# Turned counts by transposing DMAs in a graph convolution, and an edge loop with half-height attribute products

## The diff under test

In the convolution the turned tiles are no longer made by TensorE and VectorE. SyncE loads each tile twice: as it is, for the degrees, and through a transposing DMA that writes the turned blocks, into four buffers; the first loads are issued in the block before. In the edge loop the attribute weights are kept once in each half of the partitions, and each tile's product with them runs over its own 64 partitions; the two halves of a pair write different banks of `p_pre`, whose order of tiles is changed for it. The fp32 one-hot for the sums becomes a copy of the bf16 one by ScalarE. The gathers' wait for sums, before their third tile, is gone.

```diff
-            rowsT = [sb(f"g_rowsT{q}", [P, NT, P], F16, ctx) for q in range(2)]
+            rowsT = [sb(f"g_rowsT{q}", [P, NT, P], F16, ctx) for q in range(4)]
...
+            rowsT_in = [sem(f"g_rowsT_in{q}") for q in range(4)]
+
+            def load_rows(sp, t, q):
+                sp.dma_start(rows[q][:], by_src[bass.ds(t * P, P), :]).then_inc(rows_in[q], 16)
+
+            def load_turned(sp, t, q):
+                sp.dma_start_transpose(rowsT[q][:], by_src[bass.ds(t * P, P), :]).then_inc(rowsT_in[q], 16)
...
+                    for t in range(2):
+                        load_rows(sp, t, t)
+                    for t in range(4):
+                        load_turned(sp, t, t)
...
                 def source_tiles(engine, work):
 
-                    with engine.Fori(0, NT // 2) as i:
-                        for q in range(2):
-                            work(i * 2 + q, q, i)
+                    with engine.Fori(0, NT // 4) as i:
+                        for q in range(4):
+                            work(i * 4 + q, q, i)
 
                 @block.sync
                 def _(sp):
-                    def load(t, q, i):
-
-                        sp.wait_ge(blocks, t * 5 + 5)
-                        sp.nop().then_inc(waits_passed, 1)
+                    def load_over(t, q):
                         sp.wait_ge(counted, t + 1)
                         sp.nop().then_inc(waits_passed, 1)
-                        sp.dma_start(rows[q][:], by_src[bass.ds(t * P, P), :]).then_inc(rows_in[q], 16)
-
-                    source_tiles(sp, load)
-                    load(NT - 1, 0, 0)
+                        load_rows(sp, t, q % 2)
+                        sp.wait_ge(conv_ready, t - 3)
+                        sp.nop().then_inc(waits_passed, 1)
+                        load_turned(sp, t, q)
+
+                    for t in (2, 3):
+                        sp.wait_ge(counted, t + 1)
+                        load_rows(sp, t, t % 2)
+                    with sp.Fori(1, NT // 4) as i:
+                        for q in range(4):
+                            load_over(i * 4 + q, q)
+                    load_over(NT - 1, 0)
 
                 @block.tensor
                 def _(pe):
-                    pe.nop().then_inc(blocks, 10)
-
-                    def turn(t, q, b):
-
-                        pe.wait_ge(blocks_out, t * 5 + b + 1)
-                        for k in range(5):
-                            m = nc.tensor.transpose(p_block[(b + q) % 2][:, k, :], rows[q][:, (b * 5 + k) * P:(b * 5 + k + 1) * P], ident16[:])
-                        m.then_inc(blocks, 1)
-
-                    def convolve(q, b):
-                        for k in range(b * 5, b * 5 + 5):
-                            m = nc.tensor.matmul(p_conv[q][:].rearrange("p n d -> p (n d)"), rowsT[q][:, k, :],
+                    def work(t, q, i):
+                        pe.wait_ge(rowsT_in[q], i * 16 + 16)
+                        pe.wait_ge(x_added, t + 1)
+                        for k in range(NT):
+                            m = nc.tensor.matmul(p_conv[q % 2][:].rearrange("p n d -> p (n d)"), rowsT[q][:, k, :],
                                                  hw_parts[:, k].rearrange("p n d -> p (n d)"), start=(k == 0), stop=(k == NT - 1))
-                        return m
-
-                    def work(t, q, i):
-
-                        ahead = not (isinstance(t, int) and t == NT - 1)
-                        if ahead:
-                            pe.wait_ge(rows_in[1 - q], (i + q) * 16 + 16)
-                        pe.wait_ge(blocks_out, t * 5 + 7)
-
-                        pe.wait_ge(x_added, t + 1)
-                        for b in range(5):
-                            if ahead:
-                                turn(t + 1, 1 - q, b)
-                            m = convolve(q, b)
                         m.then_inc(conv_ready, 1)
 
-                    pe.wait_ge(rows_in[0], 16)
-                    for b in range(5):
-                        turn(0, 0, b)
                     source_tiles(pe, work)
-                    work(NT - 1, 0, 0)
+                    work(NT - 1, 0, NT // 4)
 
                 @block.scalar
                 def _(act):
                     act.nop().then_inc(counted, 2)
 
-                    def count_row(t, q, i):
-                        act.wait_ge(rows_in[q], i * 16 + 16)
+                    def count_row(t, q, n):
+                        act.wait_ge(rows_in[q], n * 16 + 16)
                         act.wait_ge(counted, t + 2)
                         nc.scalar.activation(row_copy[:], rows[q][:], ACT.Copy, accum_out=column(degsrc, t)).then_inc(counted, 1)
...
-                    def take(t, q):
-                        for b in range(5):
-                            dve.wait_ge(blocks, t * 5 + b + 11)
-                            nc.vector.tensor_copy(rowsT[q][:, b * 5:b * 5 + 5, :], p_block[(b + q) % 2][:]).then_inc(blocks_out, 1)
...
-                        take(t + 1, 1 - q)
-                        finish(t, q)
+                        finish(t, q % 2)
...
-                attr_w = sb("attr_w", [P, 2, D], F32, inner)
+                attr_w = sb("attr_w", [P, D], F32, inner)
...
-                            sp.wait_ge(w_zero, 2)
-                            sp.dma_start(attr_w[0:ED, 0, :], a["m_W1T"][2 * D:]).then_inc(m_in, 16)
-                            sp.dma_start(attr_w[ED:, 1, :], a["m_W1T"][2 * D:]).then_inc(m_in, 16)
+                            for half in range(2):
+                                sp.dma_start(attr_w[half * ED:(half + 1) * ED, :], a["m_W1T"][2 * D:]).then_inc(m_in, 16)
...
-                p_pre = [ps(f"p_pre{q}", [P, 4, D], F32, inner) for q in range(2)]
+                p_pre = [ps(f"p_pre{q}", [P, 2, 2, D], F32, inner) for q in range(2)]
...
-                                if u == 2 and not isinstance(g, int):
-                                    pool.wait_ge(sums_ready, g * 2 - 3)
-                                    pool.nop().then_inc(waits_passed, 1)
                                 nc.gpsimd.indirect_dma_start(
                                     col_rows[q][:, u, :], None, col_dram,
                                     bass.IndirectOffsetOnAxis(ap=idx[q][:, u:u + 1].bitcast(U32), axis=0)).then_inc(rows_in[q], 16)
...
-                                nc.tensor.matmul(p_pre[q][:, 2 * v:2 * v + 2, :].rearrange("p u d -> p (u d)"), attrT[q][:, v, :],
-                                                 attr_w[:].rearrange("p k d -> p (k d)"), start=True, stop=False)
-                                for u in (2 * v, 2 * v + 1):
-                                    for n in range(3):
-                                        r = nc.tensor.matmul(p_pre[q][:, u, :], hotT[q][:, u, :],
-                                                             row_parts[:, bass.ds(tiles[u], 1), n, :].rearrange("p o d -> p (o d)"),
-                                                             start=False, stop=(u % 2 == 1 and n == 2))
+                                for half in range(2):
+                                    own = slice(half * ED, (half + 1) * ED)
+                                    nc.tensor.matmul(p_pre[q][:, half, v, :], attrT[q][own, v, :], attr_w[own, :],
+                                                     start=(v == 0), stop=False, skip_group_check=True)
+                            for u in range(4):
+                                for n in range(3):
+                                    r = nc.tensor.matmul(p_pre[q][:, u % 2, u // 2, :], hotT[q][:, u, :],
+                                                         row_parts[:, bass.ds(tiles[u], 1), n, :].rearrange("p o d -> p (o d)"),
+                                                         start=False, stop=(u >= 2 and n == 2), skip_group_check=True)
                             r.then_inc(pre_done, 1)
...
+                        def widen_hot(g, q):
+                            act.wait_ge(turn_hot_ready, g + 1)
+                            if not (isinstance(g, int) and g < 2):
+                                act.wait_ge(sums_ready, g * 2 - 2)
+                            nc.scalar.copy(sum_hot[q][:], turn_hot[q][:]).then_inc(sum_hot_ready, 1)
+
                         def pair_of(i, slot, n):
                             finish(i * 2, 0)
+                            widen_hot(i * 2 + 1, 1)
                             prepare(i * 2 + 2, 0, i + 1, slot, n)
                             finish(i * 2 + 1, 1)
+                            widen_hot(i * 2 + 2, 0)
                             prepare(i * 2 + 3, 1, i + 1, slot + 1, n)
...
-                        def choose_again(q, u):
-                            return TS(sum_hot[q][:, u, :], iota_row[:], local[q][:, u:u + 1], None, ALU.is_equal)
+                        def banked(ap):
+                            return ap[:].rearrange("p (v h) d -> p h v d", h=2)
 
                         def sum_parts(g, q, i):
```

(47 more changed lines are left out.)

## The program it belongs to

```python
# third layer (x normalized before)
h = x @ W + b
agg = jax.ops.segment_sum(h[col], row, num_segments=n)
deg = jax.ops.segment_sum(jnp.ones((edge_index.shape[1],), dtype=h.dtype), row, num_segments=n)
inv_deg = jnp.where(deg > 0, 1.0 / jnp.where(deg > 0, deg, 1.0), 0.0)
return agg * inv_deg[:, None]
...
# fourth layer: edge_attr has 64 columns
edge_in = jnp.concatenate([h[row], h[col], edge_attr], axis=-1)
msg = jax.nn.relu(edge_in @ W1.T + b1) @ W2.T + b2
agg = jax.ops.segment_sum(msg, row, num_segments=h.shape[0])
```

## Baseline

| | us |
|---|---|
| median of 3 runs | 4188.31 (4181.5 to 4195.95) |
| profiled execution, its own time | 4191.61 |
| its span | 4189.9 |

### One profiled run, no edit

One profiled execution on the slowest core, in us unless ns is written; L12 is line 12 of the kernel. 1 busy time (PEld: TensorE's weight loads), 2 busy tenths in 40 slices (PEclk: granted clock), 3 DMA queues, 4 the chain that ended last, 5 costly groups with the idle time before them and its releaser, 6 DMA issues. The chain is left out here.

```text
span 4189.9 us, 64487 instructions
## 1 busy us (share of the span) xinstructions
PE 3384.0 (81%) x15864; PEld 2247.7 (54%) x15865; DVE 2459.1 (59%) x7777; ACT 1058.5 (25%) x2561; POOL 2138.2 (51%) x1868
## 2 busy tenths in 40 slices
PE   6376777777787887767989898988697788888878
PEld 4144555555555565554555555554455555555544
DVE  8756777777777777774121312132555566666668
ACT  0121222222222222224131313131444332232222
POOL 0356877888888888701635363620000455555510
PEclk9887777777777777788999998999798999999989
DMA  6258565565555565614535353532131333333320
GB/s 254 49 136 286 130 139 131 133 139 133 139 132 140 135 137 130 127 11 123 177 109 167 120 186 107 173 113 78 43 120 63 96 99 97 98 99 99 98 55 22
DMA packets 490926, 505.23 MB, mean 121 GB/s; under 512 B 225547, under 2 KB 396009, under 8 KB 490743
## 3 DMA queue, kind: packets, MB, share of 16 engines
q0 software_dynamic: 141664, 236.21, 23.3%
q1 hardware_dynamic: 336458, 248.05, 21.0%
q10 hardware_dynamic: 12749, 20.33, 1.4%
HBM read 433.87 MB, written 70.53 MB: 120 GB/s over the span
## 5 line engine op out<-in xcount | busy, mean ns | idle before, releaser
L1050 PE MATMUL p_out<-rows,hot 128*128 128x266 f32 x2048 | 824.4, 558 | 31.1 <-DVE rows L1172 20.1
L975 POOL DMA_INDIRECT count_dram<-number,place x384 | 656.3, 1709 | 160.8 <-issue 115.1
L1050 PEld LDWEIGHTS p_out<-rows,hot 128*128 128x128 f32 x2048 | 520.8, 274 | 227.3 <-DVE rows L1172 91.1
L1592 POOL DMA_INDIRECT rec_dram<-records,edge_place x416 | 407.3, 979 | 460.1 <-PE p_hi L1625 224.7
L967 POOL DMA_INDIRECT rows<-att_dram,idx x512 | 551.1, 1076 | 163.5 <-issue 136.2
L2116 POOL DMA_INDIRECT col_rows<-col_dram,m_idx x440 | 418.1, 950 | 380.7 <-PE p_sum L2159 205.7
L1523 PE MATMUL p_hi<-cbuf,parts 128*128 128x400 f16 x1750 | 586.1, 335 | 5.5 <-issue 5.5
L1522 PE MATMUL p_lo<-cbuf,parts 128*128 128x400 f16 x1750 | 586.0, 335 | 4.2 <-issue 4.2
L1550 DVE TENSOR_TENSOR node_sum<-p_hi,low_sb 128x400 f32<-128x400 f32 x80 | 45.9, 574 | 588.4 <-ACT low_sb L1541 533.0
L1172 DVE TENSOR_TENSOR rows<-rows 128x512 f32<-128x512 f32 x512 | 349.5, 683 | 0.2 <-ACT rows L941 0.2
L1033 PE MATMUL p_top<-rhs,hot 128*128 128x17 f32 x1024 | 184.7, 317 | 177.0 <-DVE rhs L1111 139.4
(11 more groups left out here) (391 smaller groups left out, 5933.5 us busy)
## 6 DMA issues: line engine op xcount, KB each, us to landing
cbuf<-count_dram SPq DMA_DIRECT2D x40, 2500.0 KB
dl_rep<-dl_dram SPq DMA_DIRECT2D x128, 256.0 KB
count_dram<-zeros SPq DMA_DIRECT2D x20, 1000.0 KB, 21.5
g_rows<-count_dram SPq DMA_DIRECT2D x25, 800.0 KB, 4.3
rec_dram<-blank ACTq DMA_DIRECT2D x1, 17600.0 KB
records<-in_edges POOLq DMA_DIRECT2D x32, 520.0 KB
key_rep<-key_dram SPq DMA_DIRECT2D x64, 256.0 KB
m_attrs<-rec_dram SPq DMA_DIRECT2D x110, 128.0 KB
```

The source lines that it names most:

```text
L975: nc.gpsimd.indirect_dma_start(count_dram, bass.IndirectOffsetOnAxis(ap=place[r][:, n, c:c + 1].bitcast(U32), axis=0), number[r][:, 2 * n ...
L1050: m = nc.tensor.matmul(p_out[q][:, side, 0:HALF], hot[k][:, u, :], rows[k][:, u, side * HALF:(side + 1) * HALF], start=(u == 0), stop=(u = ...
L1592: nc.gpsimd.indirect_dma_start(rec_dram, bass.IndirectOffsetOnAxis(ap=edge_place[:, at:at + 1].bitcast(U32), axis=0), records[b % 3][:, j, ...
```

## Measured

New time over old: 1.0104, so slower.

The changed kernel takes 4232.53 us (median of 9 runs, 4223.32 to 4239.51) against 4188.09 us: ratio 1.0104, with a 95% interval of 1.0088 to 1.0120. It is 44 us slower where 110 us less were forecast, and the time lies outside the range.

A forecast was written before the change was run, and what follows sets the result against it. The prediction took TensorE to set the convolution's pace and to be close to the bound in the edge loop. It summed 4188 - 25 (convolution) - 85 (edge loop) to about 4078 us, range 3990 to 4185.

The forecast's parts named there:

- TensorE as the bound of the edge loop: Edge loop: TensorE's rows sum to 6.6 us of about 6.7 us a group; 5.9 us a group expected, 85 us won.
- The removed wait: Edge loop: GpSimd's wait of 187 us for sums is removed, beside gathers costing 4.8 us a group.
- The half-height attribute products: Edge loop: two products over 64 partitions side by side save up to 1.1 us a group, a third of it taken back.
- A gain of 25 us: Convolution: TensorE's transposes, taken as 35 us, go; doubled tile loads by DMA nearly keep up, so 25 us won.
- The feared case: Convolution: a turned tile takes 18 us instead of 5.5, costing 250 us more, 4350 us in all; slower given 0.18.
- the chance given to a slower kernel: Whole kernel: 0.18 for slower, its strongest path being slow turned tiles in the convolution, 4350 us in all.

## Looking back

### Why the prediction was wrong

**The main cause.** The edge loop became slower because GpSimd's indirect gathers no longer wait for the sums of two groups earlier. Taking away that wait alone, from a kernel with the new convolution and the old loop, brought 4150.6 us to 4221.4 us (ratios to the kernel before 0.9915 and 1.0091); putting it back alone in the changed kernel brought 4232.5 us to 4133.3 us (1.0104 and 0.9893). The loop went from 6.64 to 7.19 us a group in the first pair and from 7.43 to 6.49 in the second.

**The step that failed: TensorE as the bound of the edge loop.** The prediction added up TensorE's records, 6.6 us a group of a 6.7 us group, and concluded that TensorE was close to the bound, so that shorter products would shorten the loop to 5.9 us, a gain of 85 us. (The three rows of TensorE that it points to make 5.8 us; the turns, whose rows it does not show, make up the rest.) Merged over their overlaps, the records kept TensorE busy for only 608 of 720 us, 5.6 us a group. The old loop with its gathers left out takes 5.43 us a group with the same work on TensorE, which is then busy for 531 of 540 us: that is near what TensorE needs, and the other 1.2 us went with the gathers. The bound was the ring through GpSimd: four gathers in a row, 4 x 0.95 + 3 x 0.30 = 4.7 us, then a pause of 1.9 us (median) until GpSimd's wait for sums ended, together 6.6 us. The records' sum misled because records overlap, and because the end of a record of TensorE is not the time at which others can go on.

**The removed wait was booked as no cost.** The prediction noted 187 us of GpSimd's waiting for sums and that it was removed, as if the gathers would then merely start earlier; it named no way in which this could hurt. The wait was the place where the loop paused. Without it a row of four gathers in the changed kernel is followed by a longer chain: 1.1 us until ScalarE's copy of the one-hot, which waits for sums, starts, 0.5 us more until the index copy starts, 1.0 us more until the next gather, a median pause of 2.65 us, and 4.7 + 2.65 = 7.35 us, against 7.43 us a group measured. (After rows of eight the pause was 5.9 us.) GpSimd waited 230 us for the index copy where it had waited 187 us for sums. That the loss comes from the missing wait is shown; that it comes link by link through this chain is read from the timeline. The links are not independent: with gathers of 16 rows instead of 128 a row of four was 0.44 us shorter, but the pause grew to 3.0 us, and a group still took 7.30 us.

**TensorE's clock followed.** The pauses left TensorE idle for up to 4.57 us at a time, against 2.37 us in the loop before; the granted clock of the loop fell from 0.98 to 0.87, and the sums of one group took 3.73 us in a stretch granted 0.50, against 1.95 us at 1.00. With the wait put back the grant was 0.97. How much of the loss the clock makes is not shown. It is not its origin: without gathers, the same shorter products ran at a grant of 1.00 and 5.14 us a group, and the changed kernel with its attribute products over 128 partitions again had a grant of 0.92 in the loop and was no faster, at 7.45 us a group.

**The half-height attribute products were sized rightly, and paid little.** They were forecast to fall from 2.2 us a group by up to 1.1. Their records fell to 1.17 us a group (122.2 us over 104 groups, with the gathers' wait put back), so two products over 64 partitions do run side by side (before and after, the same number of columns goes through for a group). But with the wait in place they and ScalarE's one-hot together bring 4150.6 us only to 4133.3 us, with intervals that overlap (0.9890 to 0.9940 and 0.9859 to 0.9926), instead of 85 us: the ring through GpSimd stayed. Without gathers, where the old loop keeps TensorE busy for 98% of the time, they shorten a group from 5.43 to 5.14 us (one run each).

**ScalarE's copy of the one-hot is not guilty.** It stands ahead of the index copy in ScalarE's order and waits for sums, and was the first suspect. With VectorE's one-hot back, the changed kernel took 4258.5 us, and with the index copy moved ahead of it 4255.5 us, both longer than 4232.5 us. With the gathers' wait put back the kernel is fast although the copy stays.

**The convolution was right.** A gain of 25 us was forecast; the new convolution alone took 4150.6 us against 4187.3 us, 37 us less. In the changed kernel its products run over 145.4 us instead of 169.6 us, and start earlier, since their first loads are issued in the block before. The feared case, a turned tile of 18 us, which no row had priced, did not come, so the chance given to a slower kernel was spent on another path than the one that made it slower: turned loads landed after 7.0 us (median, 6.1 to 11.8), both streams together moved 237 GB/s over the stretch, and TensorE waited 5.8 us for them. At a DMA share of 0.96 there is little left. The Trainium skill, "DMA: Bandwidth & Descriptors", section "Latency and other measured facts", gives 261 GB/s as the effective rate of transposing DMAs with a non-contiguous middle dimension, measured on one kernel, and some 350 to 400 GB/s for a contiguous one; here no run has them alone, and the 237 GB/s hold a plain stream as well, so no run here tests either figure.

**What stays open.** Why TensorE's results come late while gathers run is not settled. It goes with GpSimd's gather instructions: in the old loop ScalarE's copy of the turned attributes starts 2.26 us after the end of TensorE's record (median), and with the gathers left out 0.11 us, while with 16 rows in each gather instead of 128 the loop stayed at 7.30 us a group. The delay is not fixed: in the changed kernel the same copy starts after 0.04 us (median), and it is the sums that come late, taken up by ScalarE's copy of the one-hot 1.79 us after the end of their record (median; 0.15 us without gathers). The trace of the kernel before also holds the times of the semaphores, and they show the signals late, not ScalarE: the turn's signal comes 2.16 us after the end of its record (median; 0.01 us without gathers), and ScalarE starts 0.10 us after the signal. In one group the records of the row products, the attributes' turn, the one-hots' turn and the first sums end at 3503.78, 3504.00, 3504.81 and 3505.75 us, and their signals come together, at 3506.08, 3506.14, 3506.20 and 3506.26 us, although the records of the sums begin at 3504.65. So it looks as if signals are held and then let go at once; since the ends of TensorE's records are modelled, this does not prove it, and what holds them no run here tells.

### What to carry to other kernels

A sum of an engine's records close to the period does not make that engine the bound: look at when its results are taken up, and at which other engine's work that moment follows. A wait of an engine off the apparent bound can be what paces a ring; before it is removed, ask what will end the next wait, here an index copy that stands behind the whole group. When a bundle of parts loses, undo each alone: two of three undone here made it no better, and the third carried all of the loss.

### What the runs showed of the hardware

- Beside rows of indirect gathers on GpSimd, ScalarE's copy of a result of TensorE started 2.26 us after the end of TensorE's record in the old loop (median), about 1.1 us after the last gather's end; without gathers it started after 0.11 us. In the changed loop the same copy started after 0.04 us (median), so the delay is not fixed. The Trainium skill, "SBUF — State Buffer", section "SBUF: two separate sides", says that TensorE's port never waits on another engine and that only VectorE and GpSimd share one. By that rule a port would not be what holds TensorE's results; no run here tests a port, and the delay beside the gathers is measured all the same.
- A gather instruction took GpSimd 0.84 us for 16 rows and 0.95 us for 128, so most of it is paid for the instruction and not for its rows.
- Two fp32 products over 64 partitions each, on different halves of the array and into different banks, took about half the time of one pair's product over 128 partitions: 1.17 us a group against 2.2 us. The Trainium skill, "TensorEngine Tiling (Array Packing)", section "Key Properties", says that different tiles can load weights and multiply in parallel; the trace agrees for the products: eight records over 256 columns took 1.13 us in a group, where eight of the sums, over 128 partitions and as many columns, took 1.95 us.
